# Issuing the four key chunks of probabilities times values in one run instead of one per unit

### Which function is being tuned?

```python
def attn(x, w_q, w_k, w_v, w_o):              # E=256, 16 heads of 16, 512 tokens
    q, k, v = (split_heads(x @ w.T) for w in (w_q, w_k, w_v))
    q, k = apply_rope(q), apply_rope(k)
    att = softmax(einsum('bqhd,bkhd->bhqk', q, k) / sqrt(16))
    return einsum('bhqk,bkhd->bqhd', att, v).reshape(b, s, 256) @ w_o.T

x = layernorm(x + attn(x, w_q, w_k, w_v, w_o))
base = x @ W_base + b_base
# each of 8 autoencoders reconstructs x; the one with the least error picks the adapter
recon = relu(x @ W_enc[n] + b_enc[n]) @ W_dec[n] + b_dec[n]
a = connected_idx[argmin_n(mean((recon - x) ** 2))]
x = layernorm(x + base + relu(x @ W_down[a] + b_down[a]) @ W_up[a] + b_up[a])
```

### What does the change do?

A table says at which unit, counted from the start of a group, which key chunks are issued. Before, chunk c stands at unit c of the group, for c from 0 to 3. Now all four stand at unit 1, one behind the other, 32 matmul instructions in a row (four chunks, four heads, two instructions each). Nothing is said of the other work, and the function `values` with its waits is the same.

```diff
@@ constants @@
 SLOTS = B * 2 * PAIRS
 LAG = 6
+VALUES_AT = {1: (0, 1, 2, 3)}
 PR_RING = 3
 UNITS = 4
@@ the loop over units on TensorE @@
                 if 0 <= i < SLOTS:
                     max_scores(i, k)
                 for g in range(SLOTS // 2):
-                    c = u - UNITS * (2 * g + 1 + LAG + 1)
-                    if 0 <= c < TT:
+                    for c in VALUES_AT.get(u - UNITS * (2 * g + 1 + LAG + 1), ()):
                         values(g, c)
                 for step in STEPS:
                     piece = u - STARTS[step]
```

### Where does the old version spend its time?

The page is one execution under the profiler, slowest core; times in us unless marked ns, Lnnn a source line. Parts: engine busy times, 40 slices in busy tenths (PEclk is TensorE's granted clock), DMA queues, the critical chain, the costliest instruction groups (busy, mean ns, idle before and its releaser), DMA issues.

```text
span 228.2 us, 4252 instructions; the slowest of 8 cores (224.8 to 228.2 us)
## 1 busy us (share of the span) xinstructions
PE 206.0 (90%) x1574; PEld 128.6 (56%) x1574; DVE 144.6 (63%) x327; ACT 123.5 (54%) x261; POOL 62.7 (27%) x76
## 2 busy tenths in 40 slices
PE   7897594599999899899999999999999999999990
PEld 2553481476643343453375745448576745999870
DVE  3596377356776985888973598975576431248345
ACT  2346145324978797885755556757456588213110
POOL 2067428716468675550100000200000110002003
PEclk9999589577999999999999999999999999999997
DMA  5859979120029949849400000000000001000102
GB/s 123 259 112 120 237 142 123 19 70 1 4 58 129 208 76 117 89 76 170 84 1 3 0 3 3 0 4 0 1 3 1 3 0 49 0 0 4 46 0 92
DMA packets 16088, 13.86 MB, mean 61 GB/s; under 512 B 3666, under 2 KB 14867, under 8 KB 16003
## 3 DMA queue, kind: packets, MB, share of 16 engines
q1 hardware_dynamic: 15588, 12.09, 29.9%
q0 software_dynamic: 480, 1.51, 3.0%
HBM read 6.12 MB, written 1.05 MB: 31 GB/s over the span
## 4 chain that ended last, share of the span: by engine, by line
PE 68%; DVE 13%; DMA 8%; ACT 3%; issue 3%; SPq 2%; POOL 2%; DVEq 0%; ACTq 0%
PE work L1057 27%; PE ps_o L1057 13%; PE ps_m L1057 12%; PE ps_s L1057 12%; DMA ks<-parts 5%; DVE mx L797 3%; DMA trig<-sinT 3%; DVE bn L859 1%; DVE x L874 1%; PE work L1175 1%; ACT parts L561 1%; ACT pr L568 1%; POOL rstd L522 1%; PE work L1216 1%; PE work L1206 1%
## 5 line engine op out<-in xcount | busy, mean ns | idle before, releaser
L797 DVE TENSOR_REDUCE mx<-ps_m 128x1 f32<-128x512 f32 x128 | 86.0, 687 | 44.0 <-PE ps_m L1057 42.5
L568 ACT ACTIVATE pr<-ps_s 128x512 f32<-128x512 f32 x128 | 75.3, 599 | 43.3 <-PE ps_s L1057 42.6
L1057 PE MATMUL ps_m<-ks,qs 96*128 96x512 bf16 x128 | 51.7, 405 | 11.5 <-DMA ks<-parts 9.1
L1057 PE MATMUL ps_s<-qs,ks 98*128 98x256 bf16 x256 | 50.5, 279 | 0.9 <-ACT pr L568 0.7
L522 POOL TENSOR_TENSOR rstd<-ve,mhalf 128x1 f32<-128x1 f32 x16 | 8.8, 565 | 113.6 <-DVE ve L869 113.6
L1057 PE MATMUL ps_o<-pr,vs 128*17 128x256 f32 x512 | 39.7, 385 | 0.0
L1057 PEld LDWEIGHTS ps_s<-qs,ks 98*128 98x128 bf16 x256 | 17.3, 99 | 24.7 <-ACT pr L568 14.6
L1057 PE MATMUL work<-xt,wqkv 128*128 128x512 f32 (+1 forms) x60 | 27.1, 518 | 1.5 <-ACT xt L561 1.0
L1057 PEld LDWEIGHTS ps_m<-ks,qs 96*128 96x128 bf16 x128 | 12.9, 101 | 18.2 <-issue 9.8
L1057 PEld LDWEIGHTS ps_o<-pr,vs 128*17 128x17 f32 x512 | 8.7, 95 | 18.3 <-issue 17.2
L1057 PEld LDWEIGHTS work<-xt,wqkv 128*128 128x128 f32 x60 | 13.3, 242 | 7.8 <-issue 4.9
(11 more groups left out here) (134 smaller groups left out, 248.5 us busy)
## 6 DMA issues: line engine op xcount, KB each, us to landing
ks<-parts SPq DMA_DIRECT2D x22, 128.0 KB, 4.6
qs<-parts SPq DMA_DIRECT2D x12, 128.0 KB, 5.4
qs<-parts SPq DMA_DIRECT2D x21, 64.0 KB, 2.7
xraw<-xT SPq DMA_DIRECT2D x4, 256.0 KB, 4.6
x<-x SPq DMA_DIRECT2D x1, 1024.0 KB, 7.8
out<-x SPq DMA_DIRECT2D x4, 256.0 KB, 2.2
turning<-wup SPq DMA_DIRECT2D x1, 520.0 KB
x<-encT POOLq DMA_DIRECT2D x1, 512.0 KB, 7.7
```

The lines of the kernel that those rows point to most:

```text
L568: nc.scalar.activation(pr[:, i % PR_RING, k % 2, 2 * (k // 2):2 * (k // 2) + 2, :], ps_s[:, k % 2, :, :], ACT.Exp, scale=float(HD) ** -0.5 ...
L797: nc.vector.tensor_reduce(mx[:, h // HC, k % 2, h % HC:h % HC + 1], ps_m[:, k % 2, :], AX_X, ALU.max).then_inc(mx_st, 1)
L1057: return nc.tensor.matmul(dst, lhsT, rhs, start=first, stop=last, skip_group_check=True)
```

### What were the times without the change?

| what | value |
|---|---|
| time, median of 3 runs | 230.95 us (230.83 to 230.98) |
| span of the profiled execution, slowest core | 228.2 us |
| spans of the eight cores | 224.8 to 228.2 us |
| TensorE matmul busy | 206.0 us, 90% |
| VectorE busy | 144.6 us, 63% |
| ScalarE busy | 123.5 us, 54% |
| GpSimd busy | 62.7 us, 27% |
| first and last `ps_o<-pr,vs` matmul | 61.0 and 194.6 us |

### Did it help?

Change in run time: -0.85%.

The kernel with the four chunks in one run takes 229.17 us (median of 11 runs) against 230.98 us for the kernel before (11 runs): 1.8 us less, a ratio of 0.9915 with an interval of 0.9894 to 0.9937. The forecast was 226.8 us.

The account below looks back on a forecast made before the run. TensorE was taken to set the pace from 61 to about 195 us. Fifteen groups at about 0.6 us give at most 9.5 us; about half keep most, 4 us less: 226.8 us, range 222.5 to 231.0 us.

Parts of the forecast that it names:

- The price of a switch: In attention, going over to the values costs about 0.09 us; a lone chunk about 0.65 us, one in a row 0.47 us.
- some 9.5 us at most: Upper limit of the gain: 15 groups at about 0.6 us each, the last group being partly in a row already.
- where the forecast had 0.6 us: Gain for one group of attention: four chunks in a row take 1.97 us against 2.60 us alone.
- That only about half of the groups keep their gain: Groups where VectorE has room (5.91 of 10 us) and pieces fill the units keep most of theirs, 4 us in all.
- the products find their exponentials done: At the run of four, unit 1 does the exponentials a chunk needs, so no new wait is expected there.
- That the rest of the groups come out even in the sum: Where VectorE is nearly full (9.71 of 10 us), TensorE waits and gains nothing or loses some tenths.
- its slower rival, at 233 us: Beside layer norms and projections, VectorE's forced idle, about 1 us in ten groups or so, outweighs the switches; slower 0.17.
- waits behind VectorE: Units without their chunk take TensorE 0.45 us, less than a maximum's 0.69 us, so TensorE waits where VectorE is nearly full.

### Why was the prediction right in its direction and wrong in its size?

**The main cause.** Four chunks in one run save 9.0 us of TensorE time (the products keep it busy for 30.7 us instead of 39.7), but a chunk in each unit had also been the work that covered VectorE's maximum (0.69 us) and ScalarE's exponential (0.60 us) of that unit. With the chunks gathered, both engines run dry for part of the run's 1.86 us, for they have two buffers each, and afterwards TensorE waits for them. The loss shrinks when these two engines have less to do: with the maxima and the exponentials halved, the run of four was worth 5.7 us (226.11 to 220.37) instead of 1.8 us. And it has its place: with the run in only six of sixteen groups, the longest of the twelve beside which maxima are still taken and so those with the most other TensorE work, the kernel took 226.32 us against 230.21 us, and from the first of the groups to the end of the span it was 3.6 us faster on every core, from 3.5 us saved. The other ten groups save 5.5 us more and make it 1.4 us slower. That leaves 2.2 us on a core whose clock stays up, 1.1 us on one whose clock falls during attention, and 1.8 us were measured.

**The price of a switch: right.** The forecast had a run at 1.97 us against 4 x 0.65 = 2.60 us, and some 9.5 us at most for the kernel. Measured were 0.09 + 1.86 = 1.95 us for a run and 9.0 us in all. The Trainium skill, page "TensorEngine Tiling (Array Packing)", section Key Properties, says that changing the tiling mode drains TensorE. The traces fit that: the values work on 17 columns per head beside full-width matmuls, and going over to them takes 0.31 us after a maxima matmul, where scores follow after 0.22 us; how much of the 0.09 us between them is such a drain, no run here shows. The price depends on the neighbour, which the forecast left out. In group 7, which begins at 119.5 us, a lone chunk stands between maxima and a piece of the second layer; core 4 of before and then core 7 of after:

```profile
119.28 0.39 PE L1057 MATMUL ps_s<-qs,ks 98*128 98x256 bf16 x2
119.52 0.38 PE L1057 MATMUL ps_m<-ks,qs 96*128 96x512 bf16 x1
119.83 0.63 PE L1057 MATMUL ps_o<-pr,vs 128*17 128x256 f32 x8
120.38 0.62 PE L1057 MATMUL work<-x1T,wenc 128*128 128x256 f32 x3
...
121.20 0.40 PE L1057 MATMUL ps_s<-qs,ks 98*128 98x256 bf16 x2
```

```profile
119.56 0.39 PE L1058 MATMUL ps_s<-qs,ks 98*128 98x256 bf16 x2
119.80 0.38 PE L1058 MATMUL ps_m<-ks,qs 96*128 96x512 bf16 x1
119.83 0.70 PE L1058 MATMUL work<-x1T,wenc 128*128 128x256 f32 x3
...
120.73 0.40 PE L1058 MATMUL ps_s<-qs,ks 98*128 98x256 bf16 x2
```

The unit takes 1.92 us with the chunk and 1.17 us without: a chunk costs 0.75 us there, and the group gains 1.0 us, where the forecast had 0.6 us.

**That only about half of the groups keep their gain: right.** Six groups held 3.6 us, near the 4 us of the forecast. It was right, too, that the products find their exponentials done: TensorE is idle 0.0 us just before them.

**That the rest of the groups come out even in the sum: wrong, and this is the step that failed.** The forecast itself said that TensorE would gain nothing "or lose some tenths" where VectorE is nearly full, and then put no loss into its sum of 4 us; only its slower rival, at 233 us, had one, of about 1 us a group. Three such groups became longer by 0.3 to 0.4 us each and the stretch after the maxima by 0.3 us, 1.4 us together on cores with the same clock. Without a fall of the clock the run of four is worth 2.2 us from the first group to the end of the span, 3.8 us with the maxima taken over half of the keys, and 5.6 us with the exponentials halved as well: VectorE took some 1.6 us and ScalarE some 1.8 us.

**ScalarE and the stretch after the maxima: missed.** The forecast looked for waits behind VectorE. In the last groups there are no maxima any more, ScalarE is busy for only 6.65 us of the 10 us from 180 us on (core 2 of after; busy us of TensorE, TensorE's weight loads, VectorE, ScalarE and GpSimd), and the run of four costs there all the same.

```profile
180.00:190.00 10.00, 8.91 (x97) 5.28 (x89) 3.66 (x12) 6.65 (x17) 1.84 (x4) 1.00 0.08 26
```

One group, first units, core 4 of before and core 7 of after:

```profile
186.05 0.39 PE L1057 MATMUL ps_s<-qs,ks 98*128 98x256 bf16 x2
...
189.58 0.39 PE L1057 MATMUL ps_s<-qs,ks 98*128 98x256 bf16 x2
```

```profile
184.60 0.93 PE L1058 MATMUL ps_s<-qs,ks 98*128 98x256 bf16 x4
...
185.46 1.92 PE L1058 MATMUL ps_o<-pr,vs 128*17 128x256 f32 x32
...
187.32 0.61 PE L1058 MATMUL ps_s<-qs,ks 98*128 98x256 bf16 x4
187.75 1.09 ACT L569 ACTIVATE pr<-ps_s 128x512 f32<-128x512 f32 x2 [0.96 <-PE ps_s L1058]
...
188.40 0.39 PE L1058 MATMUL ps_s<-qs,ks 98*128 98x256 bf16 x2 [0.47 <-ACT pr L569]
```

The same four units take 189.58 - 186.05 = 3.53 us before and 188.40 - 184.60 = 3.80 us after. ScalarE idles 0.96 us at the end of the run; then the scores of two units take 0.4 us, its exponentials 1.09 us, and TensorE waits 0.47 us. So an engine with room on average set the pace here, because its work came in bursts larger than its buffers.

**The clock: missed.** On four of the eight cores of after the granted clock fell once during attention, which cost 1.1 us there; the last section has the rows.

**What stays open.** Even with both engines light, 3.3 us of the 9.0 us don't arrive. On two cores with the same clock, TensorE's waits for the other engines from group 0 on still rise there by 2.3 us (1.6 to 3.9 us): 1.0 us of it for the exponentials, and most of the rest for layer norms and for VectorE's division behind the products. These were not taken away in a run, and the last 1.0 us is not accounted for. How often the clock falls was counted in the profiled executions only.

### What carries over to other kernels?

Gathering small matmuls of another shape saves the switches (here 0.65 to 0.75 us for a lone chunk, 0.43 us for a further one in a run), but only where the units that lose them still have TensorE work longer than what the other engines do per unit. So decide it stretch by stretch: with the run in the six groups that had such work the kernel gained some 3.2 us, with it everywhere 1.8 us. Before moving work out of a unit, ask what that work was covering, and compare the length of the run with the buffers of the engines that it starves, not with their average load.

### What did the runs show of the hardware that was not expected?

The granted clock fell in the middle of attention although TensorE was never idle for more than 0.4 us at a time in the 10 us before. Windows of two cores of the same execution of after (busy us of TensorE, TensorE's weight loads, VectorE, ScalarE and GpSimd; then the granted clock), core 7 and then core 3:

```profile
106.00:110.00 4.00, 3.15 (x17) 1.20 (x15) 3.76 (x11) 2.95 (x6) 1.09 (x2) 1.00 1.00 180
110.00:114.00 4.00, 3.73 (x45) 1.85 (x43) 3.96 (x9) 2.44 (x7) 0.00 (x0) 1.00 0.35 69
```

```profile
106.00:110.00 4.00, 3.14 (x16) 1.07 (x13) 3.90 (x12) 2.81 (x6) 1.09 (x2) 0.96 1.00 183
110.00:114.00 4.00, 4.00 (x29) 2.05 (x31) 3.27 (x8) 2.52 (x7) 0.00 (x0) 0.61 0.30 59
```

Both cores wait for VectorE in that stretch alike; on core 3 the clock then goes to 1.2 GHz for part of the next one, on core 7 it stays at 2.4 GHz. From the maxima of unit 72 to those of unit 96 core 3 takes 29.42 us and core 7 28.36 us, so the fall costs 1.1 us. It came on four of the eight cores of after, on six of the run with two chunks at a time (between 70 and 90 us), and on none of before, of the run with six groups, or of the runs with light engines in this part. So the run of four alone doesn't bring it about: with light maxima it fell on no core. Since the time is that of the slowest core, a stretch in which TensorE waits more may cost twice, by the wait and by a slower clock behind it; that the waits cause the fall is not shown, for core 7 waited as long as core 3 and kept its clock. The Trainium skill, page "TensorE: Matmul & The Clock Gate", Part 1, says that the clock has two states and follows how busy TensorE has lately been. The traces show the two states; what decided between cores 3 and 7, with 3.14 and 3.15 us busy of 4 us, they don't show.
